# Down projection of a routed feed-forward layer: three 128-column matmuls into one set of PSUM columns, in place of a 256- and a 128-column matmul and an addition on VectorE

### What does this kernel compute?

```python
def _L0_ffn_ref(x, Wr, br, ln_g, ln_b, W1, b1, W2, b2):   # N=8192, D=128, E=8, H=512
    ...                                                   # router, top_idx, weights, layer norm xn
    xe = xn[None, :, :] * ln_g[:, None, :] + ln_b[:, None, :]
    h = jax.nn.gelu(jnp.einsum('end,edh->enh', xe, W1) + b1[:, None, :], approximate=False)
    y = jnp.einsum('enh,ehd->end', h, W2) + b2[:, None, :]
    ...
    out = (weights[:, :, None] * sel).sum(axis=1)
```

### Which lines change?

```diff
@@ VectorE: evacuation of a unit @@
-            def output_first(u, k, lag, done):
+            def output(u, k, lag, done):
...
                 ve.wait_ge(down_done[n], done(k, lag))
-                first, _, to = output(n)
                 bias = b2_all[:, bass.ds(at, D)]...to_broadcast([P, HALVES, D])
-                ve.scalar_tensor_tensor(to, first, scl[:, 4:5], bias, ALU.mult, ALU.add).then_inc(halfway[n], 1)
-
-            def output_second(k, lag, done):
-                n = slot(k, lag)
-                ve.wait_ge(halfway[n], done(k, lag, 2))
-                _, second, to = output(n)
-                ve.scalar_tensor_tensor(to, second, scl[:, 4:5], to, ALU.mult, ALU.add).then_inc(evacuated[n], 1)
+                sums = bank[4 + n % 2][:, 0:UNIT].rearrange("p (a d) -> p a d", a=HALVES)
+                ve.scalar_tensor_tensor(ob[:, n, :, :], sums, scl[:, 4:5], bias, ALU.mult, ALU.add).then_inc(evacuated[n], 1)
@@ VectorE: order within a unit @@
-                    output_first(u, k, 3, done)
+                    output(u, k, 3, done)
...
                     first_parts(k, 1, done)
-                if done(k, 3) is not None:
-                    output_second(k, 3, done)
...
                     second_parts(k, 1, done)
@@ TensorE: down projection @@
                 for c in range(HC):
                     for a in range(HALVES):
-                        def wide():
-                            return pe.matmul(o[:, a * UNIT:(a + 1) * UNIT], hp[:, n % 3, 0, s],
-                                             w2p[:, bass.ds(w + 2 * c * P, 2 * P)], start=(c == 0 and a == 0),
-                                             stop=(c == HC - 1 and a == HALVES - 1))
-                        def narrow():
-                            return pe.matmul(o[:, a * UNIT:a * UNIT + P], hp[:, n % 3, 1, s],
-                                             w2p[:, bass.ds(w + 2 * c * P, P)], start=False, stop=False)
-                        if c == 0:
-                            wide()
-                            narrow()
-                        else:
-                            narrow()
-                            mm = wide()
+                        to = o[:, a * P:(a + 1) * P]
+                        pe.matmul(to, hp[:, n % 3, 1, s], w2p[:, bass.ds(w + 2 * c * P, P)],
+                                  start=(c == 0 and a == 0), stop=False)
+                        for part in range(2):
+                            mm = pe.matmul(to, hp[:, n % 3, 0, s], w2p[:, bass.ds(w + (2 * c + part) * P, P)], start=False,
+                                           stop=(part == 1 and c == HC - 1 and a == HALVES - 1))
```

More of the change, by code:

```diff
@@ L1049, in second_parts @@
                 ve.wait_ge(hi_done[n], done(k, lag))
-                ve.wait_ge(halfway[n], done(k, lag, 2, 1))
+                ve.wait_ge(halfway[n], done(k, lag))
                 ve.scalar_tensor_tensor(hp[:, n % 3, 1, :], hf[:, n % 2, :], scl[:, 1:2], hp[:, n % 3, 0, :],
                                         ALU.mult, ALU.subtract).then_inc(split_done[n], 1)
-            def output(n):
-                two = bank[4 + n % 2][:, :].rearrange("p (a w d) -> p a w d", a=HALVES, w=2)
-                return two[:, :, 0, :], two[:, :, 1, :], ob[:, n, :, :]
-            def output_first(u, k, lag, done):
+            def output(u, k, lag, done):
                 n = slot(k, lag)
@@ L1097, in _ @@
             for lag in (3, 2, 1):
-                output_first(NU, REST, lag, at_end)
+                output(NU, REST, lag, at_end)
                 if lag == 3:
                     first_parts(REST, 1, at_end)
-                output_second(REST, lag, at_end)
                 if lag == 3:
```

### What does the profiler show before the change?

How to read it: one execution, slowest core, us unless ns; L and a number is a source line. 1 busy time by engine, 2 the same in 40 slices (tenths; PEclk the granted TensorE clock), 3 DMA queues, 4 the chain that set the end, 5 groups by cost and what they waited for, 6 DMA issues and landing times.

```text
span 470.1 us, 10907 instructions
## 1 busy us (share of the span) xinstructions
PE 298.1 (63%) x2723; PEld 266.4 (57%) x2724; DVE 364.2 (77%) x959; ACT 300.0 (64%) x614; POOL 308.7 (66%) x373
## 2 busy tenths in 40 slices
PE   1458979679014000005999999999999999981000
PEld 0448958567003000003899999999999999971000
DVE  5878989694886770001999999999999999991796
ACT  3678688830025150002999999999999999980763
POOL 2034777777777797770388888888888888885000
PEclk9999999775555555556999999999999999997555
DMA  6895111111111231113123333333232323210999
GB/s 175 249 330 179 46 52 51 51 48 50 55 56 51 79 124 51 51 51 94 55 84 96 86 87 91 91 90 91 86 96 83 90 84 95 71 48 19 370 372 324
DMA packets 54241, 51.15 MB, mean 109 GB/s; under 512 B 7517, under 2 KB 48813, under 8 KB 54214
## 3 DMA queue, kind: packets, MB, share of 16 engines
q1 hardware_dynamic: 45574, 33.98, 24.3%
q0 software_dynamic: 8640, 16.87, 10.9%
HBM read 28.49 MB, written 23.14 MB: 110 GB/s over the span
## 4 chain that ended last, share of the span: by engine, by line
PE 42%; POOL 22%; issue 18%; DVE 7%; DMA 4%; ACT 4%; POOLq 1%; SPq 0%; ACTq 0%; DVEq 0%
POOL pool L474 21%; PE bank L1282 20%; PE bank L1300 13%; PE bank L1305 6%; DVE res L1114 3%; PE bank L1264 3%; DMA pool<-rows,pos 2%; ACT xt L563 1%; DVE res L1119 1%; DMA res<-in_x_dram 1%; DMA shared<-picked 1%; ACT xn_first L580 1%; ACT shared L647 1%; POOL picked L520 1%; POOLq L474 0%
## 5 line engine op out<-in xcount | busy, mean ns | idle before, releaser
L474 POOL DMA_INDIRECT pool<-rows,pos x128 | 134.0, 1047 | 67.4 <-issue 61.0
L647 ACT ACTIVATE shared<-bank,b1T,scl 128x256 f32<-128x256 f32 x284 | 136.9, 562 | 56.2 <-PE bank L1282 49.7
L520 POOL DMA_INDIRECT picked<-shared,kept x142 | 140.0, 986 | 43.1 <-issue 32.3
L1300 PE MATMUL bank<-w2p,shared 128*128 x568 | 105.3, 273 | 2.5 <-DVE shared L1051 2.5
L1282 PE MATMUL bank<-shared,w1p 128*128 128x256 f16 x852 | 105.9, 275 | 0.4 <-ACT shared L647 0.3
L1051 DVE SCALAR_TENSOR_TENSOR shared<-shared,scl 128x1024 f16<-128x1024 f32 x71 | 90.9, 1280 | 0.6 <-ACT shared L655 0.5
L1305 PE MATMUL bank<-w2p,shared 128*128 x568 | 89.8, 219 | 0.0
L1282 PEld LDWEIGHTS bank<-shared,w1p 128*128 x852 | 80.8, 98 | 9.5 <-issue 0.8
L1264 PE MATMUL bank<-ident,shared 128*128 128x128 f16 x284 | 28.1, 222 | 56.4 <-DMA shared<-pool 56.4
L1300 PEld LDWEIGHTS bank<-w2p,shared 128*128 128x128 f16 x568 | 55.6, 98 | 8.7 <-issue 3.1
L1305 PEld LDWEIGHTS bank<-w2p,shared 128*128 128x128 f16 x568 | 55.6, 98 | 1.6
(11 more groups left out here) (185 smaller groups left out, 460.4 us busy)
## 6 DMA issues: line engine op xcount, KB each, us to landing
shared<-pool SPq DMA_DIRECT2D x71, 129.0 KB, 2.1
shared<-picked SPq DMA_DIRECT2D x16, 512.0 KB, 6.3
res<-in_x_dram SPq DMA_DIRECT2D x8, 512.0 KB, 5.8
out_dram<-res SPq DMA_DIRECT2D x16, 256.0 KB, 6.0
picked<-shared,kept POOLq DMA_INDIRECT x142
w1f<-in_L_ffn_W_dram SPq DMA_DIRECT2D x1, 2048.0 KB, 11.3
w2f<-in_L_ffn_W_dram SPq DMA_DIRECT2D x4, 512.0 KB, 9.9
pool<-rows,pos POOLq DMA_INDIRECT x128, 2.3
```

The costliest lines, as they stand in the source:

```text
L474: po.indirect_dma_start(pool, bass.IndirectOffsetOnAxis(ap=pos[:, g, b, which:which + 1], axis=0), rows[:, g, b, :], None, bounds_check=E ...
L520: po.indirect_dma_start(picked, bass.IndirectOffsetOnAxis(ap=kept[:, n, a:a + 1], axis=0), ob[:, n, a, :], None, bounds_check=2 * N - 1, o ...
L647: ins = act.activation(hf[:, k % 2, c * UNIT:(c + 1) * UNIT], bank[2 * (k % 2) + c // 2][:, (c % 2) * UNIT:(c % 2 + 1) * UNIT], ACT.Gelu, ...
L1300: return pe.matmul(o[:, a * UNIT:(a + 1) * UNIT], hp[:, n % 3, 0, s], w2p[:, bass.ds(w + 2 * c * P, 2 * P)], start=(c == 0 and a == 0), st ...
```

### What were the times without the change?

| | value |
|---|---|
| median time | 472.68 us |
| span of the profiled execution | 470.1 us |
| TensorE busy | 298.1 us (63%), 2723 matmuls |
| TensorE weight loads | 266.4 us (57%), 2724 |
| VectorE busy | 364.2 us (77%), 959 instructions |
| ScalarE busy | 300.0 us (64%), 614 instructions |
| GpSimd busy | 308.7 us (66%), 373 instructions |
| chain that ended last | PE 42%; POOL 22%; issue 18%; DVE 7%; DMA 4%; ACT 4% |

### What was predicted before the run?

The prediction took TensorE to set the pace: twenty-four short matmuls add 0.00 to 0.06 us per unit, 0 to 4 us over 71 units, taken as 2 us, and VectorE's saving adds nothing. It forecast 474.5 us, between 470.8 and 482.

### Did it help?

The edit cost 1.7% of the run time.

The kernel after takes 480.62 us (median of 4 runs, 479.62 to 481.4) against 472.74 us for the kernel before: a ratio of 1.0166, 95% interval 1.0129 to 1.0203, or 7.9 us slower. The profiled execution spans 478.8 us against 470.1 us.

What follows compares the result with a forecast made beforehand.

Steps and rivals of the forecast that it cites:

- TensorE sets the pace and VectorE's saving is worth nothing: Steady stretch: TensorE busy all 20.00 us of the window; taking 34.0 us off VectorE, which follows, pays nothing.
- 24 short matmuls with their loads keep about 56 ns: Down projection: priced like row transposes, 55 to 57.5 ns each, twenty-four take 1.32 to 1.38 us against 1.32.
- The prediction's 2 us for all 71: Down projections of 71 units: 0.00 to 0.06 us more per unit, 0 to 4 us in all, taken as 2 us.
- this was the whole sum: TensorE's side: eight more matmuls and weight loads per unit, columns still 3,072, were the only cost counted, 2 us.
- The prediction's case for a slow end: Down projection: twenty-four short matmuls at 64 ns take 1.54 us, 0.22 us more, ending near 488 us; slower: 0.45.
- the steady stretch is uniform: Steady stretch: one unit repeats every 2.85 us, and its gain of 0.00 to 0.06 us holds for 71 units.
- GpSimd's backlog might drain and shorten the tail: End of the stage: backlog of about one unit drains as VectorE disturbs GpSimd less, up to 2.6 us off; faster: 0.08.

### Why was the prediction right in direction and range, and short by 6 us?

The prediction leaned to a small loss: 474.5 us, in a range of 470.8 to 482, with "within 0.5%" as likely as "slower". The kernel took 480.62 us against 472.74, a ratio of 1.0166 (1.0129 to 1.0203).

The main cause of the outcome: TensorE's sequencer, which computes the weight addresses and loads weight offsets from SBUF into registers, falls behind the array in the first two units of each pass (the loop over the 71 units does six of them in a pass). Those units take 3.36 and 3.08 us on average against 2.87 for the others, (0.49 + 0.21) x 9 passes = 6.3 us of the 7.9. The program loads there, once more, the offsets of the two units whose down projections are due. With these two register loads left out of the changed kernel, and every matmul kept, all units take 2.87 to 2.88 us and the time is 475.22 us, on a chip where the kernel before took 473.44.

The time lies inside the range, but that is in part luck: the only reason that the prediction gave for a time so high was a slower matmul, which did not come about.

- **That TensorE sets the pace and VectorE's saving is worth nothing: right in the steady stretch.** With the matmul split alone and both evacuations kept, the kernel took 482.53 us, ratio 1.0152 (1.0096 to 1.0208), and 54 units took 161.47 us against 161.45 with the whole change; over the whole loop and its end the two differ by 0.4 us in the traces. VectorE's evacuation now waits 19.3 us for TensorE, and 0.9 us before. The prediction counted 34.0 us of busy time for the instructions that went; VectorE's busy time fell from 364.2 to 343.3 us, 20.9 us, as the records of its instructions overlap.
- **That 24 short matmuls with their loads keep about 56 ns: right.** They take 1.34 us, 55.8 ns each, which makes a unit 2.87 us in place of 2.85; with the two register loads left out, 54 units took 1.1 us more than before. The prediction's 2 us for all 71 was a fair size for this part.
- **That this was the whole sum: wrong, and here the prediction failed.** It priced the instructions of the array and left out those of the sequencer, which the profile does not count as busy. The prediction's case for a slow end mentioned "more addresses to form" but priced it as 64 ns for every matmul, 488 us. In truth no matmul is slower; the sequencer drops behind at certain places. Two things did it together. First, cutting the 256-column matmul gave its second half an address of its own, 8 register instructions per down projection for 4, at 0.12 us each; added alone to the kernel before, without any matmul, they took it to 477.14 us against 473.44. Second, the sequencer's lead levels off at the same count of matmuls, and short ones last less long: at the branch that closes a pass it is 1.65 us before and 1.12 us now. From the branch to the first semaphore wait behind it the sequencer needs 0.9 us, which leaves 0.75 us of lead before and 0.23 us now, too little for the next register load, 0.30 us. The kernel with 24 short matmuls and the old 4 addresses took 477.45 us, which shows that the short matmuls have such a part; that it is by the lead is read off the traces, and no run changed the lead alone. Over the nine passes the addresses alone cost 2.8 us and the short matmuls alone 2.7 us of late units, both together 6.3 us, more than their sum.
- **That the steady stretch is uniform: wrong in the kernel after.** The price was taken from one unit and multiplied by 71. The unit measured (2.85 us) was right before for all units from the fifth on, but the sequencer needed 2.58 us in the first unit of a pass (median; 2.73 us at most), 0.27 us under the pace, and had only 0.75 us of lead there. The prediction looked at neither. After, it needs 3.07 us in each of the first two units, over the 2.87 us of the matmuls.
- **That GpSimd's backlog might drain and shorten the tail: it did not.** From the start of the last matmul to the end of the last store it is 7.16 us before (424.88 to 432.04) and 7.15 us after (431.68 to 438.83).

The profiled spans differ by 8.7 us, somewhat more than the medians. The 54 units are 7.4 us of that and the first 12 units 0.3; what lies before the loop and behind the stores differs by -0.8 and +1.9 us. That last part was 38.1 us in the profiled run before and 38.9 to 39.9 us in the others, also where nothing in it had changed; why stays open.

### What carries over to other kernels?

Splitting a matmul whose weights lie at a run-time offset costs register instructions as well as array time: count the distinct addresses that a pass forms, and the register loads, and set the sequencer's time per unit (semaphore to semaphore in the trace) against the array's. That sum is not enough: with short matmuls and the old 4 addresses the sequencer needed 2.59 us in the first unit of a pass, against 2.87 us of matmuls, and the unit took 3.18 us. What counts too is the sequencer's lead. In these traces it levels off at a count of matmuls, so short ones make it short in time, and it is smallest right behind the loop branch: place no register load there that could be kept or made earlier. And taking work off an engine that follows the pace buys nothing, here 20.9 us of VectorE's busy time.

### What did the runs show of the hardware?

- A register instruction for a weight address mostly comes every 0.11 to 0.13 us on TensorE's sequencer, though it is recorded with only 32 to 51 ns. A register load from SBUF is recorded with 0.30 us, and with its own address instruction it holds the sequencer 0.47 us (270.10 to 270.57 in the kernel after). The matmuls and weight loads between two address instructions add almost nothing: the spacing stays 0.12 us with one pair between them or two.
- A backward branch is recorded with 0.21 to 0.25 us, and 0.89 us (median, kernels before and after) pass from its start to the wait before the first up projection of the next pass, the first register load included.
- A lack of instructions shows in the waits as "issue" on the weight loads, 3.9 us and 2.0 us between 240 and 400 us of the span, while the nine passes lost 6.3 us. Kernel after, waits of the weight loads in that stretch (us in total, times, longest):

```profile
PEld bank L1267 <- issue: 3.9, 11, 0.5
PEld bank L1285 <- issue: 2.0, 12, 0.2
```

The kernel before has no such row there.
